# Weighting and summing each expert's output on VectorE instead of ScalarE and GpSimd

### Which function is being tuned?

```python
def ffn(x, gw, uw, dw):
    return silu(x @ gw.T) * (x @ uw.T) @ dw.T
# ref_ffn: a shared expert for every token, plus 8 routed experts, of which each token uses two
acc = shared_ffn(xf)
for e in range(8):
    acc = acc + ffn(xf, gate[e], up[e], down[e]) * comb[:, e:e + 1]
# the recurrence, one token after the other, in two layers
gate = sigmoid(u_t); cand = tanh(v_t + h @ W_h.T + b_h)
h = gate * cand + (1 - gate) * h
# the whole
x = x + 0.5 * ref_ffn(layernorm(x))      # "a"
x = x + recurrent_layers(layernorm(x))   # two of them
x = x + 0.5 * ref_ffn(layernorm(x))      # "b"
```

### Which lines change?

One VectorE operation (`gather`) reads dn from PSUM, multiplies it by the expert's weight and adds the sum so far. The buffers `weighted` and their semaphores go. It stands in the odd half step of the slot that `plan` gives it, after the scan and feed of that step; `plan` keeps these slots away from those with a hidden product for "a", as before, and from the list `DVE_BUSY`.

```diff
-ACT_BUSY = (7, 9, 12, 22, 25, 37, 44)
+DVE_BUSY = (13, 15, 25, 27, 39, 51)
...
-            busy = set(ACT_BUSY) | {slot % STEPS for slot in made}
+            busy = set(DVE_BUSY) | {slot % STEPS for slot in made}
...
-        weigh_at = {h: [None if slot is None else 2 * slot for slot in weigh_slots[h]] for h in "ab"}
-        accumulate_at = {h: [None if slot is None else 2 * slot + 1 for slot in weigh_slots[h]] for h in "ab"}
+        gather_at = {h: [None if slot is None else 2 * slot + 1 for slot in gather_slots[h]] for h in "ab"}
...
-                pool.tensor_tensor(acc[:], weighted[h][:], so_far[:], ALU.add).then_inc(acc_done[h], 1)
...
-                act.activation(weighted[h][:], dn[win.parity(w + e)][:, cols[h]], ACT.Copy,
-                               scale=weight).then_inc(weighted_ready[h], 1)
...
+            def gather(win, h, w, d, e):
+
+                acc = (acc_a if h == "a" else acc_b)[win.parity(d)]
+                dve.wait_ge(dn_ready, win.count(FFNS, w + 1, e + 1))
...
+                if e == 1:
+                    dve.wait_ge(ffn_in[h].sem["pool"], ffn_in[h].past(win, "pool", "mix", d))
+                dve.wait_ge(acc_done[h], win.count(FFNS, d, e))
+                so_far = (x0 if h == "a" else x2)[win.parity(d)] if e == 0 else acc
+                weight = 0.5 if e == 0 else comb[h][win.parity(w)][:, e - 1:e]
+                dve.scalar_tensor_tensor(out=acc[:], in0=dn[win.parity(w + e)][:, cols[h]], scalar=weight,
+                                         in1=so_far[:], op0=ALU.mult, op1=ALU.add).then_inc(acc_done[h], 1)
...
                     for h in "ab":
+                        for j, w, on in jobs_at(win, k, gather_at[h]):
+                            for hh, d in on:
+                                if hh == h:
+                                    gather(win, h, w, d, j // CHUNKS)
+                    for h in "ab":
                         for j, w, on in jobs_at(win, k, multiply_at[h]):
...
-                        pe.wait_ge(weighted_ready[hh], win.count(FFNS, d, e - 1))
+                        pe.wait_ge(acc_done[hh], win.count(FFNS, d, e - 1))
```

More of the change, by code:

```diff
@@ L200, in macaron @@
         comb = {h: [sb(f"comb_{h}{q}", [TOK, EXPERTS]) for q in range(2)] for h in "ab"}
-        weighted = {h: sb(f"weighted_{h}", [TOK, P]) for h in "ab"}
         silu = [sb(f"silu{q}", [P, 2 * TOK]) for q in range(2)]
@@ L260, in macaron @@
         dn_ready = sem("dn_ready")
-        weighted_ready = {h: sem(f"weighted_ready_{h}") for h in "ab"}
         acc_done = {h: sem(f"acc_done_{h}") for h in "ab"}
@@ L307, in plan @@
                          b=[slots[10 * (j + BEHIND) + 2] for j in range(JOBS)])
-            busy = set(ACT_BUSY) | {slot % STEPS for slot in made}
-            weighs = {h: [None] * JOBS for h in "ab"}
+            busy = set(DVE_BUSY) | {slot % STEPS for slot in made}
+            gathers = {h: [None] * JOBS for h in "ab"}
             for j in range(CHUNKS - 1, JOBS, CHUNKS):
@@ L316, in plan @@
                     busy.add(slot % STEPS)
-                    weighs[h][j] = slot
-            return products, made, downs, weighs
-        product_slots, silu_slots, down_slots, weigh_slots = plan()
+                    gathers[h][j] = slot
+            return products, made, downs, gathers
+        product_slots, silu_slots, down_slots, gather_slots = plan()
         begin = [2 * slots[0] for slots in product_slots]
@@ L583, in window @@
                             token_consts()
[L584 to L588, removed]
                     if win.active(0, TILES):
@@ L674, in window @@
                                            scale=1.0 / Z_SCALE).then_inc(c_ready[l], 1)
[L675 to L679, removed]
                     for j, w, on in jobs_at(win, k, silu_at):
@@ L846, in multiply @@
                                          op1=ALU.mult).then_inc(hid_ready[h], 1)
+            def gather(win, h, w, d, e):
+                acc = (acc_a if h == "a" else acc_b)[win.parity(d)]
+                dve.wait_ge(dn_ready, win.count(FFNS, w + 1, e + 1))
+                if e == 0:
+                    if h == "a":
+                        dve.wait_ge(in1.sem["pool"], in1.past(win, "pool", "saved", d - 2))
+                    else:
+                        dve.wait_ge(out_stored, win.count(32, d, 0))
+                if e == 1:
[5 more added lines that the diff above has]
+                                         in1=so_far[:], op0=ALU.mult, op1=ALU.add).then_inc(acc_done[h], 1)
             def window(win):
```

### What does the profiler show before the change?

How to read it: one execution, slowest core, us unless ns; L and a number is a source line. 1 busy time by engine, 2 the same in 40 slices (tenths; PEclk the granted TensorE clock), 3 DMA queues, 4 the chain that set the end, 5 groups by cost and what they waited for, 6 DMA issues and landing times.

```text
span 973.6 us, 35949 instructions
## 1 busy us (share of the span) xinstructions
PE 914.7 (94%) x11796; PEld 759.0 (78%) x11796; DVE 775.7 (80%) x4842; ACT 537.8 (55%) x3074; POOL 367.0 (38%) x870
## 2 busy tenths in 40 slices
PE   4599999999999999999999999999999999999998
PEld 3577788888888888788788888888878887877777
DVE  3546788889898989898888989898989897876553
ACT  3433455566565666566666666666656565544344
POOL 2522323434434353525353434434343524121222
PEclk9789999999999999999999999999999999999999
DMA  8000000000000000000000000000000000000000
GB/s 241 6 1 4 2 6 2 6 2 3 8 3 8 2 8 2 8 2 7 4 3 8 2 8 2 8 3 8 2 8 3 5 3 4 3 6 2 5 1 7
DMA packets 12297, 10.18 MB, mean 10 GB/s; under 512 B 2032, under 2 KB 11088, under 8 KB 12112
## 3 DMA queue, kind: packets, MB, share of 16 engines
q1 hardware_dynamic: 12112, 7.89, 2.8%
HBM read 6.84 MB, written 1.05 MB: 8 GB/s over the span
## 4 chain that ended last, share of the span: by engine, by line
PE 75%; DVE 13%; issue 5%; ACT 4%; SPq 2%; POOL 1%; DMA 0%; DVEq 0%; POOLq 0%; ACTq 0%
PE gu L983 31%; PE zb L1029 21%; PE dn L1005 20%; DVE hist L867 8%; ACT feed L672 3%; DVE feed L893 2%; DVE hidden L844 1%; PE zb L920 1%; PE zb L914 1%; SPq L416 1%; PE zb L933 1%; DVE fn_a L728 1%; DMA bo<-b_out 0%; DVE y L728 0%; ACT silu L683 0%
## 5 line engine op out<-in xcount | busy, mean ns | idle before, releaser
L672 ACT ACTIVATE feed<-zb 128x4 f32<-128x4 f32 x2048 | 286.8, 178 | 379.4 <-PE zb L1029 375.5
L983 PE MATMUL gu<-xs,w_hi 128*128 128x256 f16 (+3 forms) x2160 | 423.8, 269 | 21.7 <-DVE hidden L844 10.5
L867 DVE TENSOR_TENSOR_SCAN hist<-coef,feed 128x24 f16<-128x24 f32 x2048 | 341.2, 204 | 102.3 <-ACT feed L672 56.4
L1029 PEld LDWEIGHTS zb<-hist,wh_hi 128*128 128x128 f16 x4096 | 257.4, 96 | 149.5 <-DVE hist L867 110.1
L1005 PE MATMUL dn<-wd,hidden 128*128 128x128 f32 (+1 forms) x2028 | 368.0, 283 | 0.1
L1029 PE MATMUL zb<-hist,wh_hi 128*128 128x2 f16 x4096 | 341.7, 169 | 25.9 <-DVE hist L867 13.4
L1005 PEld LDWEIGHTS dn<-wd,hidden 128*128 128x128 f32 (+1 forms) x2028 | 288.3, 192 | 5.1 <-DVE hidden L844 0.3
L983 PE MATMUL gu<-xs,w_lo 128*128 128x256 f16 (+3 forms) x1080 | 288.0, 269 | 0.0
L1029 PE MATMUL zb<-hist,wh_lo 128*128 128x2 f16 x2048 | 271.9, 164 | 0.0
L844 DVE SCALAR_TENSOR_TENSOR hidden<-gu,silu 128x128 f32<-128x128 f32 (+1 forms) x864 | 237.7, 275 | 42.3 <-ACT silu L683 40.9
L893 DVE TENSOR_TENSOR feed<-hist 128x16 f32<-128x16 f16 (+1 forms) x1099 | 200.9, 183 | 36.6 <-issue 1.7
(11 more groups left out here) (129 smaller groups left out, 540.7 us busy)
## 6 DMA issues: line engine op xcount, KB each, us to landing
w<-expert_gate SPq DMA_DIRECT2D x4, 352.0 KB, 6.3
w<-expert_up SPq DMA_DIRECT2D x4, 352.0 KB, 7.2
x<-x SPq DMA_DIRECT2D x32, 32.0 KB, 2.0
wd<-expert_down SPq DMA_DIRECT2D x4, 256.0 KB, 6.3
out<-acc_b SPq DMA_DIRECT2D x32, 32.0 KB, 1.8
wd<-expert_down SPq DMA_DIRECT2D x2, 192.0 KB, 7.7
wi<-w_in SPq DMA_DIRECT2D x1, 256.0 KB, 6.9
w<-shared_gate SPq DMA_DIRECT2D x1, 176.0 KB, 2.4
```

The lines of the kernel that those rows point to most:

```text
L672: act.activation(c_slots, z.unsqueeze(2).to_broadcast([P, SEQS, 2]), ACT.Tanh, scale=1.0 / Z_SCALE).then_inc(c_ready[l], 1)
L867: dve.tensor_tensor_scan(out=hist[:, place(g, l):place(g, l) + STATE], data0=at_step(coef[l][d % 2], t), data1=feed[g % 2][:, l].rearrange ...
L983: mm = pe.matmul(dst, part[g][:, r], src[:, low, c], start=(g == 0 and p == 0), stop=(p == last), skip_group_check=True)
L1029: mm = pe.matmul(z, wh16[w][:, l, :], hist[:, place(g - 1, l) + slot:place(g - 1, l) + STATE:SLOTS], start=False, stop=(n == 2), skip_grou ...
```

### How fast was the old version?

| | before |
|---|---|
| time, median of 3 runs | 979.46 us (975.88 to 981.12) |
| profiled execution: its time, its span | 975.68 us, 973.6 us |
| granted TensorE clock, mean of the span | 0.991 |
| busy: TensorE / VectorE | 914.7 us (94%) / 775.7 us (80%) |
| busy: ScalarE / GpSimd | 537.8 us (55%) / 367.0 us (38%) |
| chain that ended last, by engine | TensorE 75%, VectorE 13%, ScalarE 4% |
| ScalarE weighting, L654 | 128 + 128 operations with a weight by row, 367 and 366 ns each |
| GpSimd addition, L540 | 128 + 128 operations on acc, 470 and 473 ns each |
| recurrence scans, L867 | 2048, the first at 63.8 us, the last at 939.8 us |

### What happened to the run time?

Change in run time: -1.1%.

| | before | after |
|---|---|---|
| time, median of 4 runs each | 979.94 us (975.88 to 981.12) | 969.31 us (966.85 to 969.94) |
| ratio | | 0.9894 (95% interval 0.986 to 0.9928) |
| profiled execution: its time, its span | 975.68 us, 973.6 us | 968.74 us, 967.0 us |
| first multiplication of the recurrence, last scan | 63.2 us, 939.8 us | 56.3 us, 932.0 us |

The kernel became faster by 1.1%. One trace is not exact to better than 2 or 3 us: the recurrence of the old kernel, first scan to last, took 876.0 us here and 878.6 us in the first experiment, which leaves it as it is.

The account below looks back on a forecast made before the run. The prediction took the recurrence's step, about 1100 of them, as the bound: the ring over TensorE, ScalarE and VectorE, and TensorE's filler. It summed 979.5 + 9 (gathers) - 6 (GpSimd's additions) to about 982 us, range 966 to 998 us.

Parts of the forecast that it names:

- The step that failed: ScalarE (55% busy) and GpSimd (38%) lose 256 operations each; neither was what the steps waited for, so nothing counted.
- GpSimd's additions: Beside VectorE's feed in the steps: 0.05 us in each of 256 additions, 13 us, about half counting: 6 us saved.
- The gathers: On VectorE in the steps: scans 0.1 to 0.2 us later in about 8 slots, 18 us, half hidden: 9 us added.
- free places for 10 of the 18 in a window: VectorE's slots in a window: a gather costs nothing in about 10 of 18; in about 8 a small operation shares the step.
- The step of 0.74 us with both places filled: Large operations between scan and feed and behind feed: the step still took 0.74 us, about the shortest in the trace.
- TensorE's filler: TensorE's work between two rounds of the recurrence's ring; taken to hide half of the gathers' 18 us, leaving 9 us.
- The rival that the forecast named: In the steps: late scans fall where TensorE is late anyway, GpSimd's relief counts in full; 968 us; faster by over 0.5%: 0.3.

Follow-up runs that it names:

- the first experiment: The kernel before, without GpSimd's wait for the recurrent weights ahead of setting the recurrence's constants; 971.38 us, ratio to before 0.9909.

### Why was the prediction wrong?

The forecast was 982 us, no change to speak of, in a range of 966 to 998 us; measured were 969.31 us against 979.94 us, 1.1% faster. The time fell inside the range and on the other side of the middle; that it lies inside is owed to the width of the range, since the largest term was not in the sum.

**The main cause is a stall at the start that the forecast did not count.** GpSimd works through its list in order, and in the first window it waits 9.5 us until the recurrent weights have landed, at 25.35 us. The first expert's addition stands behind that wait. ScalarE could not write its one weighted buffer again before that addition, and waited 7.64 us with the next silu behind it in its own list; without silu there was no hidden product, and TensorE stood for 6.43 us. The change takes the sum off GpSimd, and the chain is gone. With only GpSimd's wait left out of the old kernel, the ratio to before was 0.9909 (interval 0.9884 to 0.9934), about 8.9 us of the 10.4 us that the change's 0.9894 stands for; with a hold put back at the same place of ScalarE's list, the changed kernel's 0.9894 rose to 0.9964 (interval 0.9952 to 0.9975), about 6.9 us.

**The step that failed: ScalarE and GpSimd lose 256 operations each, and as neither was what the steps waited for, the forecast counted nothing for that.** The time was in the one stall above, which the sum on GpSimd passed on. The step holds for ScalarE in the steps, as far as measured: cutting its weightings from 366 to 266 ns moved the ratio from 0.9744 to 0.9742. It was read from shares of the whole span (55% and 38% busy) and from the repeating steps, and a wait that occurs once is in neither. The trace of before had it, as a wait of ScalarE on GpSimd of 7.6 us that occurs a single time.

**GpSimd's additions: 6 us were counted, about 11 us were measured in the steps and 16 us in the whole time.** The forecast took 0.05 us of delay for each of 256 additions and let TensorE hide half of it. The size of one was right; that half of it hides was not. With the additions of the routed experts cut to 8 of 128 columns, in the old kernel without GpSimd's wait, scan and feed together took 12.7 us less of VectorE (343.8 to 334.9 us and 200.2 to 196.4 us), which is 0.05 us for each addition, and the stretch from first to last scan became 11.4 us shorter (878.6 to 867.2 us). So nearly all of it counts. The whole kernel gained 16.2 us (0.9909 to 0.9744), of which the traces put 2.5 us ahead of the first step and do not place the rest; the narrow additions still took 213 ns. The mechanism shows in the rows. Scans and feed, whose inputs all lie in SBUF, became shorter when the change took the additions away (204 to 197 ns and 183 to 178 ns); hidden, with one input in PSUM, did not (275 and 274 ns, and 273 ns with additions put back). With additions on unrelated buffers put into the changed kernel a pair of scans that met one took 0.59 us instead of 0.31 us, TensorE waited 20.2 us longer for the scans, and the kernel took 992.21 us.

The Trainium skill, page "SBUF — State Buffer", section "Who interferes with whom", states it: "A DVE instruction with two SBUF inputs contends with a GpSimd instruction that reads SBUF". By this rule hidden, with one input in PSUM, should be spared and scan and feed be held, and the trace agrees: 275 and 274 ns for hidden, 204 and 197 ns for the scan.

**The gathers: 9 us were counted, at least about 12 us were measured.** The forecast took 0.24 us from start to start for each, found free places for 10 of the 18 in a window, and halved the rest. The gather with a weight by row takes 349 ns where the multiplication that stood for it takes 0.28 us. The step of 0.74 us with both places filled, from which the forecast read that a gather can be free, is not about the shortest of the trace: steps with neither place filled took 0.68 us, as here from feed to feed in the kernel before.

```profile
195.16 0.17 DVE L893 TENSOR_TENSOR feed<-hist 128x16 f32<-128x16 f16 x1
195.43 0.31 DVE L867 TENSOR_TENSOR_SCAN hist<-coef,feed 128x24 f16<-128x24 f32 x2
195.84 0.18 DVE L893 TENSOR_TENSOR feed<-hist 128x16 f32<-128x16 f16 x1
```

The changed kernel with its gathers cut to 8 of 128 columns gained 11.8 us, 11.6 us of it between first and last scan, and a narrow gather still took 224 ns. So TensorE's filler seems to hide less of the gathers than the half that was assumed; which steps let the delay through was not traced.

On a base of 980 us the start is −8.9 us and GpSimd's additions −16.2 us, so the rest of the change has to be +14.7 us for the −10.4 us measured. That rest is what remains, not a check of the other two, and it is not the gathers alone. It is the distance from the old arrangement without GpSimd's wait and with narrow additions (0.9744) to the changed kernel (0.9894); their traces put 7.9 us of it between first and last scan (867.2 and 875.1 us), 3.3 us ahead of the first step (its first multiplication at 53.0 and 56.3 us), where the changed kernel still has GpSimd's wait, and 1.5 us behind the last scan. The change also put the gathers into other slots than the weightings had; what that is worth was not measured.

In the steps the forecast had 3 us more, 9 less 6. Both terms were forecast too small, and they nearly cancel: from first to last scan the old arrangement took 876.0 and 878.6 us in two traces, the changed one 875.1 and 873.3 us, so the steps became some 1 to 5 us faster. That these two nearly cancel is luck. Once GpSimd's wait is out of the old kernel (0.9909, interval 0.9884 to 0.9934), the change (0.9894, interval 0.986 to 0.9928) is not shown to be faster. The rival that the forecast named, late scans hidden and GpSimd's relief counting in full at 968 us, comes to the measured time by another road: the relief did count nearly in full, but the late scans were not hidden, and the rest came from the start.

### What carries over to other kernels?

Look once through the waits that occur a single time, above all in the start: an engine that waits in order for a load holds everything behind it in its list, and a single buffer between two engines passes the hold on. Work that moves to a busy engine can be paid for by work that it no longer has to wait for: count what GpSimd's SBUF operations do to VectorE's operations with two SBUF inputs; here it counted nearly in full, 11.4 us of 12.7 us. And in this kernel, taking away GpSimd's wait alone brought most of the gain for one line. The changed kernel still has that wait, 9.7 us long; the change without it was not run.

### What was not expected of the hardware?

GpSimd's additions cost far more beside VectorE than their share of the time suggests: 279 of them on idle buffers, 0.46 us each, lengthened the stretch from first to last scan by 19.3 us, or 0.07 us each. The start shows the same with GpSimd's copies of constants. In the kernel before they stand apart, between additions, 1.46 us each; in the changed kernel they come in one run behind GpSimd's wait, and the pairs of weight splits on VectorE (w_lo, both inputs in SBUF) that meet them take 3.02 and 1.71 us, where one that meets none takes 0.95 us. The mean of the 18 splits was 569 ns before and 674 ns after.

```profile
25.97 6.28 POOL L477 COPY coef<-factors 128x1536 f32<-128x1536 f32 x4
```

```profile
23.97 0.95 DVE L797 SCALAR_TENSOR_TENSOR w_lo<-w,w_hi 128x352 f16<-128x352 f32 x2
26.49 3.02 DVE L797 SCALAR_TENSOR_TENSOR w_lo<-w,w_hi 128x352 f16<-128x352 f32 x2
31.34 1.71 DVE L797 SCALAR_TENSOR_TENSOR w_lo<-w,w_hi 128x352 f16<-128x352 f32 x2
```

A lower clock came with TensorE's stall. In the kernel before, the granted clock was 0.94 from 18 to 24 us, where the 6.43 us of idling began, 0.50 from 24 to 30 us (the lower level of 1.2 GHz) and 0.70 from 30 to 36 us; without GpSimd's wait it stayed at 1.00 over these three stretches and fell later, to 0.68 from 36 to 45 us. In the changed kernel it was 1.00, 0.95 and 0.77. Over 12 to 53 us the mean was 0.80 before and 0.92 in both others. What the lower clock added to the stall was not measured by itself; whatever it added is in the 8.9 us.

A weight by row goes with a longer operation: gather took 349 ns with it and 290 to 292 ns with the constant 0.5, where the buffer added is another one too, and ScalarE's weighting took 367 ns against 276 ns, the same shape otherwise.
